# One core, an expert FFN, attention and the FFN again: the FFN's three stages in one block of programs, and another order of loads in attention

### What does this kernel compute?

```python
x = x + 0.5 * ffn(layernorm(x), gate_w, Wg, Wu, Wd, Sg, Su, Sd)
x = x + attention(layernorm(x), wq, bq, wk, bk, wv, bv, wo, bo)
x = x + 0.5 * ffn(layernorm(x), gate_w, Wg, Wu, Wd, Sg, Su, Sd)

# ffn, T = 4096 tokens, E = 16 experts, C = 512 tokens an expert
scores = softmax(flat_x @ gate_w.T, axis=-1).T
topk_weight, topk_idx = top_k(scores, C)
xg = flat_x[topk_idx]
h = gelu(einsum('ecd,eid->eci', xg, Wg)) * einsum('ecd,eid->eci', xg, Wu)
eo = einsum('eci,edi->ecd', h, Wd) * topk_weight[..., None]
out = zeros.at[topk_idx].add(eo) + (gelu(x @ Sg.T) * (x @ Su.T)) @ Sd.T
# attention: 16 heads, chunks of 128 tokens: softmax within each chunk, plus causal
# softmax over the means of the chunks' keys and values; then the output projection
```

### What was edited?

The three blocks of each FFN become one, and no barrier stands between its stages; the semaphores are cleared together at the end. So that all of it fits, tiles are laid over each other: the input blocks of the norm under the tiles of gelu and hidden, the normalized blocks under the shared expert's results, the tiles of routing under the experts' outputs, and one set of eight PSUM banks serves all stages. The shared expert's first unit is computed before the last block's logits, and its down product stands ahead of the last turn of logits. The search for thresholds begins one unit later (`LATE`). The last down product of the shared expert comes after the first expert's first gate and up products, and its result is taken there. The raw weights of the first expert's units 4 to 7 are loaded as the raw tiles come free in the shared stage. In attention, each chunk's shift is loaded ahead of the keys, the keys of one chunk are loaded in each chunk (before, two in the first chunk of a block and none in the last), part of the norm moves from the fourth chunk of a block to the first of the next, and one weight split and one sum of keys move forward in the prologue.

The diff, cut; what is left out moves the same statements into functions.

```diff
+    def run(self, *others):
 
         with self.nc.Block() as block:
             yield block
         with self.nc.Block() as block:
             @block.sync
             def _(sp):
-                for s in self.sems:
-                    sp.sem_clear(s)
+                for m in (self,) + others:
+                    for s in m.sems:
+                        sp.sem_clear(s)
...
-    def __init__(self, nc, m):
+    def __init__(self, nc, m, area, banks):
         self.nc = nc
-        self.GEL = [m.sb(f"gelu{s}", [P, BLK]) for s in range(2)]
-        self.HF = [m.sb(f"h{s}", [P, BLK]) for s in range(2)]
+        self.GEL, self.HF = [[area[:, k, s * BLK:(s + 1) * BLK] for s in range(2)] for k in range(2)]
         self.HP = [[m.sb(f"h_part{k}{s}", [P, BLK], F32R) for k in range(2)] for s in range(2)]
-        self.GP = [m.ps(f"g{s}") for s in range(2)]
-        self.UP = [m.ps(f"u{s}") for s in range(2)]
-        self.OP = [m.ps(f"o{s}") for s in range(2)]
+        self.GP, self.UP, self.OP = [banks[0], banks[2]], [banks[1], banks[3]], [banks[4], banks[5]]
...
+def ffn_prepare(nc, m, con, r, p, hid, x_in, acc, gate, shared_w, table):
+    X = [p.AREA[:, s, :].rearrange("p (t d) -> p t d", d=D) for s in range(4)]
+    XN = p.XN
+    nm = PrepareNorm(m, X, XN)
+    GR = m.sb("gate_raw", [P, DC, E])
+    G = [m.sb(f"gate_part{s}", [P, DC, P], F32R) for s in range(2)]
+    LS = [m.sb(f"logits_t{s}", [P, BLK]) for s in range(2)]
+    TP = [p.BANKS[2 * s:2 * s + 2] for s in range(2)]
+    LP, TL = p.BANKS[4:6], p.BANKS[6:8]
...
+        hid.product(dve, 0, 0)
+        logits(NB - 2)
+        hid.low(dve, 0, 0)
+        logits(NB - 1)
+        dve.wait_ge(lg_ready, NB)
...
+        hid.gelu(act, 0, 0)
+        hid.high(act, 0, 0)
+        logits(NB - 1)
...
+        for b in range(NB):
+            if b == NB - 1:
+                pe.wait_ge(w_lo, US)
+                p.shared_up(pe, 0, None)
+            logits(b)
+            if b + 2 < NB:
+                turn(b + 2)
+            if b > 0:
+                logits_turn(b - 1)
+        pe.wait_ge(ls_ready, NB)
+        p.shared_down(pe, 0)
+        logits_turn(NB - 1)
+    return sync, scalar, vector, tensor
...
+    def sync(sp):
+        sp.wait_ge(p.w_lo, US)
+        sp.dma_start(r.WR[:], expert_w[0:RAW].rearrange("u p w -> p u w")).then_inc(raw_loaded, 16)
...
+        for n in range(1, NB * US):
+            m_, k = n - LATE, n - LATE - SEARCH * US
+            if k >= 0:
+                p.shared_up(pe, n, lambda: step(k))
+            elif m_ > 1:
+                p.shared_up(pe, n, lambda: count(2 * m_ - 3))
+            else:
+                p.shared_up(pe, n, scores_turn if m_ == 1 else None)
+            if n > 1:
+                p.shared_down(pe, n - 1)
+            if 1 <= m_ < SEARCH * US:
+                count(2 * m_ - 2)
...
+        for n in range(1, NB * US):
+            u, m_, k = n % US, n - LATE, n - LATE - SEARCH * US
+            hid.product(dve, n, u)
+            if m_ == 0:
+                dve.wait_ge(sct_mm, 1)
+                sc.step(dve.tensor_copy(SCT, RP[0][:]))
+                compare()
+            elif k < 0:
+                update(2 * m_ - 2)
+                compare()
+            hid.low(dve, n, u)
+            if k >= 0:
+                step(k)
+            elif m_ > 0:
+                update(2 * m_ - 1)
+                compare()
+            if n - SEARCH * US in AT_SPLIT:
+                w = AT_SPLIT.index(n - SEARCH * US)
+                dve.wait_ge(w_hi, w + 1)
+                dve.tensor_tensor(r.W[1][:, US + w, :], r.WR[:, w, :], r.W[0][:, US + w, :].bitcast(F32),
+                                  ALU.subtract).then_inc(w_lo, 1)
...
+def ffn_experts(nc, m, con, r, p, s, hid, acc, expert_w, table):
+    EO = [p.ROUTE[:, q * TPB * D:(q + 1) * TPB * D].rearrange("p (t d) -> p t d", d=D) for q in range(2)]
+    TP = p.BANKS[6:8]
+    N0 = NB * US
...
+                if first(e) and u < RAW:
+                    continue
+                if first(e) and u < 2 * RAW:
+                    sp.wait_ge(p.first_w_lo, u - RAW + 1)
+                at_least(sp, w_lo, n - 2 * RAW + 1)
+                sp.dma_start(WR[:, u % RAW, :], expert_w[bass.ds(n, 1), :, :].rearrange("a p w -> p (a w)")
+                             ).then_inc(raw_loaded[u % RAW], 16)
...
+                    if u == 0 and (q or not first(i)):
+                        weigh(e - 1, 1 - q)
+                    elif u == 0:
+                        p.result(act, NB - 1)
...
+                    up(n, u, q)
+                    if u == 1:
+                        at_least(pe, eo_ready, TPB * e)
+                        if first(i) and not q:
+                            pe.wait_ge(p.y_ready, 2 * NB)
+                    if u or q or not first(i):
+                        down(n - 1, (u - 1) % UE)
+                    else:
+                        p.shared_down(pe, N0 - 1)
...
+        pe.wait_ge(p.first_x_lo, DC)
+        pe.wait_ge(p.first_w_lo, RAW)
+        loop_last(pe, half, body)
+        down(E * UE - 1, UE - 1)
...
+class Passed:
+    def __init__(self, nc, m, r, hid, acc):
+        self.nc, self.r, self.hid = nc, r, hid
+        self.XN = [m.sb(f"xn_or_y{s}", [P, TPB, D]) for s in range(2)]
+        self.ROUTE = m.sb("route_or_out", [P, 4 * BLK])
+        self.w_lo, self.first_w_lo, self.first_x_lo, self.y_ready = (
+            m.sem(n) for n in ("shared_w_lo", "first_w_lo", "first_x_lo", "y_ready"))
+        self.xn_stored = [m.sem(f"xn_stored{s}") for s in range(2)]
+        self.acc_v = acc.rearrange("(t p) c -> p t c", p=P)
+    def shared_up(self, pe, n, between):
+        b, u = n // US, n % US
+        self.hid.up(pe, n, u, [w[:, u, :] for w in self.r.W],
+                    [x[:, :, b * BLK:(b + 1) * BLK] for x in (self.r.XTH, self.r.XTL)], between)
+    def shared_down(self, pe, n):
+        b, u = n // US, n % US
+        if u == 0:
+            at_least(pe, self.y_ready, 2 * b)
+        self.hid.down(pe, n, u, US, [w[:, u, 2 * D:UW] for w in self.r.W])
+    def result(self, act, b):
+        act.wait_ge(self.hid.used, US * (b + 1))
+        if b < 2:
+            act.wait_ge(self.xn_stored[b], 16 * NB // 2)
+        self.r.wait_added(act, b % 2, b // 2)
+        for k in range(2):
+            self.nc.scalar.activation(self.XN[b % 2][:, 2 * k:2 * k + 2, :].rearrange("p t c -> p (t c)"),
+                                      self.hid.OP[k][:], ACT.Copy, scale=0.5).then_inc(self.y_ready, 1)
+    def add(self, pool, b):
+        pool.wait_ge(self.y_ready, 2 * (b + 1))
+        if b == 0:
+            pool.wait_ge(self.r.seeded, 16)
+        pool.dma_start(self.acc_v[:, b * TPB:(b + 1) * TPB, :], self.XN[b % 2][:],
+                       accum_op=ALU.add).then_inc(self.r.added[b % 2], 16)
...
+        m, mp, ms, me = (Memory(nc, ctx, name + n) for n in ("", "p_", "s_", "e_"))
+        r = Resident(m, dma_sems, layer)
+        area = m.sb("x_or_hidden", [P, 4, TPB * D])
+        banks = [m.ps(f"bank{k}") for k in range(8)]
+        hid = Hidden(nc, m, area, banks)
+        p = Passed(nc, m, r, hid, acc)
+        p.AREA, p.BANKS = area, banks
+        prepare = ffn_prepare(nc, mp, con, r, p, hid, x_in, acc, gate, shared_w, table)
+        shared = ffn_shared_and_route(nc, ms, con, r, p, hid, acc, expert_w, table)
+        experts = ffn_experts(nc, me, con, r, p, shared, hid, acc, expert_w, table)
+        block = ctx.enter_context(m.run(mp, ms, me))
+        @block.sync
+        def _(sp):
+            prepare[0](sp)
+            shared[0](sp)
+            experts[0](sp)
...
@@ -1306,14 +1322,12 @@
             load_q(1)
             for n in range(NC):
                 b, j = n // TPB, n % TPB
-                if j == 0 and b + 1 < NB:
-                    if b:
-                        store_k(b + 1)
-                    load_k(b + 1, 0)
+                if j == 0 and b + 1 < NB and b:
+                    store_k(b + 1)
                 if n + 2 < NC:
                     load_shift(n + 2)
-                if j < TPB - 1 and b + 1 < NB:
-                    load_k(b + 1, j + 1)
+                if b + 1 < NB:
+                    load_k(b + 1, j)
                 if j == 0 and b:
                     sp.wait_ge(sem["y_ready"], TPB * b)
                     sp.dma_start(out_v[:, (b - 1) * TPB:b * TPB, :],
@@ -1676,12 +1690,10 @@
                 inter_heads(n)
                 if n == 0:
                     statistics(2)
-                    norm(2)
-                if b + 3 < NB:
-                    if j == 2:
-                        statistics(b + 3)
-                    if j == 3:
-                        norm(b + 3)
+                if j == 0 and b + 2 < NB:
+                    norm(b + 2)
+                if b + 3 < NB and j == 2:
+                    statistics(b + 3)
                 if b + 2 < NB and j == 2:
                     x_means(b + 2)
                 piece(1)
@@ -1714,6 +1726,7 @@
             norm(1)
```

(234 more changed lines are left out.)

687 lines of the change are left out of this document (276 added, 411 removed).

### Where does the old version spend its time?

How to read it: one execution, slowest core, us unless ns; L and a number is a source line. 1 busy time by engine, 2 the same in 40 slices (tenths; PEclk the granted TensorE clock), 3 DMA queues, 4 the chain that set the end, 5 groups by cost and what they waited for, 6 DMA issues and landing times. The chain is left out here.

```text
span 2119.2 us, 36060 instructions
## 1 busy us (share of the span) xinstructions
PE 1936.9 (91%) x12476; PEld 1713.3 (81%) x12476; DVE 1424.8 (67%) x3036; ACT 775.1 (37%) x1354; POOL 443.5 (21%) x353
## 2 busy tenths in 40 slices
PE   5999799999999994799999994899799999999996
PEld 4787688888888884688889984787688888888886
DVE  6775476767777763677667755776477676777763
ACT  6333233333333331344444433533233333333331
POOL 0001132232323232011111110001023223232322
PEclk9999899999999997799999996999899999999998
DMA  7312444454544432734444415512344445454541
GB/s 244 89 26 41 111 110 125 108 123 110 120 112 119 116 85 70 177 105 128 118 124 124 115 39 153 164 27 36 93 115 112 125 105 125 106 121 111 119 113 20
DMA packets 154362, 227.03 MB, mean 107 GB/s; under 512 B 23893, under 2 KB 102293, under 8 KB 154005
## 3 DMA queue, kind: packets, MB, share of 16 engines
q1 hardware_dynamic: 120804, 182.51, 29.8%
q0 software_dynamic: 33024, 43.01, 12.1%
q10 hardware_dynamic: 432, 0.20, 0.0%
HBM read 170.09 MB, written 63.44 MB: 110 GB/s over the span
## 5 line engine op out<-in xcount | busy, mean ns | idle before, releaser
L117 PEld LDWEIGHTS f_e_o<-f_w_part,f_e_h_part 128*128 128x128 f32 x3072 | 406.4, 190 | 29.6 <-DVE f_e_h_part L386 8.8
L117 PE MATMUL f_e_o<-f_w_part,f_e_h_part 128*128 128x256 f32 x3072 | 414.8, 285 | 7.5 <-DVE f_e_h_part L386 7.5
L117 PE MATMUL f_e_g<-f_xth,f_w_part 128*128 128x512 f32 x1024 | 372.7, 405 | 20.7 <-PEq L143 20.7
L363 ACT ACTIVATE f_e_gelu<-f_e_g 128x512 f32<-128x512 f32 x256 | 153.8, 601 | 614.8 <-PE f_e_g L117 614.8
L117 PE MATMUL f_e_u<-f_xth,f_w_part 128*128 128x512 f32 x1024 | 361.9, 394 | 0.0
L370 DVE TENSOR_TENSOR f_e_h<-f_e_gelu,f_e_u 128x512 f32<-128x512 f32 x256 | 175.5, 686 | 261.5 <-ACT f_e_gelu L363 169.6
L996 DVE TENSOR_TENSOR f_w_part<-f_w_raw,f_w_part 128x768 fp32r<-128x768 f32 x248 | 236.3, 953 | 70.0 <-ACT f_w_part L955 70.0
L117 PEld LDWEIGHTS f_e_g<-f_xth,f_w_part 128*128 128x128 f32 x1024 | 194.7, 190 | 57.7 <-issue 21.0
L117 PEld LDWEIGHTS f_e_u<-f_xth,f_w_part 128*128 128x128 f32 x1024 | 193.3, 189 | 43.9
L955 ACT ACTIVATE f_w_part<-f_w_raw 128x768 fp32r<-128x768 f32 x248 | 209.4, 844 | 27.4 <-DMA f_w_raw<-in_expert_w 27.1
L117 PE MATMUL f_e_g<-f_xtl,f_w_part 128*128 128x512 f32 x512 | 203.7, 398 | 0.0
(11 more groups left out here) (230 smaller groups left out, 2944.2 us busy)
## 6 DMA issues: line engine op xcount, KB each, us to landing
f_w_raw<-in_expert_w SPq DMA_DIRECT2D x248, 384.0 KB, 3.1
at_k_stack<-k_rows SPq DMA_DIRECT2D x189, 64.0 KB, 2.5
at_q_stack<-q_rows SPq DMA_DIRECT2D x21, 512.0 KB, 7.5
table<-f_p_xn SPq DMA_DIRECT2D x16, 512.0 KB, 5.2
q_rows<-at_q_part SPq DMA_DIRECT2D x32, 256.0 KB, 2.5
k_rows<-at_k_part SPq DMA_DIRECT2D x32, 256.0 KB, 8.6
f_p_x<-in_x SPq DMA_DIRECT2D x8, 512.0 KB, 6.3
x_after_ffn<-f_s_y POOLq DMA_DIRECT2D x8, 512.0 KB, 6.1
```

The costliest lines, as they stand in the source:

```text
L117: ins = pe.matmul(out, lhs[a], rhs[b], start=first and n == 0, stop=last and n == 2, skip_group_check=True)
L363: self.nc.scalar.activation(self.GEL[u % 2][:], self.GP[u % 2][:], ACT.Gelu).then_inc(self.gelu_done, 1)
```

### How fast was the old version?

| | |
|---|---|
| median of three runs | 2127.76 us |
| the profiled execution, its own time | 2121.29 us |
| its span in the trace | 2119.2 us |
| mean granted TensorE clock | 0.962 |
| PE busy | 1936.9 us (91%) |
| DVE busy | 1424.8 us (67%) |
| ACT busy | 775.1 us (37%) |
| POOL busy | 443.5 us (21%) |

### What did the forecast say?

TensorE was taken to bound the FFNs, with gains at the seams between stages. Seams into the experts 35, into the shared stage 5 and attention 4 make 44 us; 41 kept gives 2087 us, range 2075 to 2102.

### Did it help?

The edit saved 2.7% of the run time.

The changed kernel takes 2072.78 us (median of four runs, 2066.33 to 2073.39), against 2128.48 us before in the same series: the ratio is 0.9727, with a 95% interval of 0.9696 to 0.9757.

The account below looks back on a forecast made before the run.

Parts of the forecast that it names:

- The direction: Whole kernel: faster, chance 0.95; within 0.5%, 0.03; slower, 0.02.
- the largest term: Both FFNs, seams into the experts: early weights and the first expert's products fill the seam, 18 and 17 us.
- the seams into the shared stage: Both FFNs: barrier idle, slow clock and hidden-tile waits go, 9 us; 2 us given back in each, 5 net.
- this stop and its low clock: First FFN's seam into the experts: TensorE awaits splits of late weights, 3.3 us, then loses 1.7 at low clock.
- the attention term: Attention: shifts no longer wait behind keys' loads, 5 us of 6.3 counted, less 1 for the norm: 4 us.
- VectorE's norm standing closer to its reader: Attention: the moved norm stands closer to its reader on VectorE, a cost of 1 us.
- small new waits: Whole kernel: allowance for small new waits, lowering the forecast gain from 44 to 41 us.
- The way to the other side: Attention: keys' loads behind shifts come late in some 28 chunks, 2.5 us each, 70 us: 2157 us; slower 0.02.

### Why was the prediction wrong?

**The direction and the largest term were right.** The change took two barriers out of each FFN, and for the seams into the experts 18 + 17 = 35 us were forecast, with 5 us for the seams into the shared stage. Up to their last matmuls the two FFNs became shorter by 21.8 and 17.7 us, 39.5 together: 36.7 at the seams into the experts, and 2.8 at the seams into the shared stage and in it, where 5 were forecast. That is the main cause of the outcome: with the FFNs changed alone the kernel took 2098.6 us against 2129.9, 31 of the 56 us. It takes two things. TensorE no longer stands still for 10.8 and 9.9 us until a barrier releases it, and the first expert's later weights are loaded in the shared stage. With these loads alone held back until the shared stage is over, the kernel took 2088.1 us instead of 2072.8: TensorE stood still for 7.4 and 8.2 us, as ScalarE and VectorE waited for weights ahead of the gelu and product that were due. In that trace the two FFNs were still 19.1 us shorter than before, of 39.5, by all the rest of the change.

The forecast gave 3.3 + 1.7 us to this stop and its low clock, its size in the kernel before. There TensorE still had the gate and up products of two units to do after the loads were asked for (224.3 to 232.5 us), without the barrier those of one (213.4 to 216.1 us), and so, by the two timelines, the same late load stops it for longer.

**The step that failed is the attention term.** The prediction said that the shift waits behind keys' loads, 6.3 us in all, and counted "5 us, less 1 for VectorE's norm standing closer to its reader": 4 us. Attention became 20.9 us shorter in the trace, and 26 us separate the kernel with the FFNs changed alone (2098.6 us) from the whole change (2072.8 us). Three things were missed:

- The idle time is only about half of what the stops cost. After a gap of 3.01 us near 1005 us TensorE ran at a granted clock of 0.50 for some ten microseconds, the same 58 matmuls began within 11.9 us instead of 8.2, and the time from this chunk's turn of heads to the next was 19.1 us instead of 13.1. Over the 31 spacings between the 32 chunks' turns of heads (the transposing of their head outputs), 14.1 us shorter in all, idle time fell by 6.8 us (23.7 to 16.9) and the time at the low clock from 18.5 us to 0.9. The prediction saw that the clock falls and priced nothing for it here, though it priced 2.4 us for it at the seam into the experts.
- The waits in one trace weren't their size in general. With the old order of SyncE's queue the same attention code took 444.3 us in one trace and 453.4 us in another, with 6.3 and 10.8 us of waits for shifts.
- The prologue wasn't in the sum. In the traces its stretch up to the first turn of heads went from 65.9 to 59.1 us. With the weight split and the sum of keys put back to their old places it took 68.2 us, TensorE waited 2.6 us again for the late split, and the kernel took 2077.5 us, 4.7 more than the changed kernel in another series.

The order of SyncE's queue, with each chunk's shift ahead of the keys' loads, made most of attention's gain. Put alone into the kernel before, it brought 2126.7 us down to 2105.4 (ratio 0.9910, 0.9880 to 0.9940), and with the old order put back into the changed kernel that took 2093.3 us, 20.5 more. A keys' load has to wait some ten microseconds for the stores of keys to land, and the shift stood behind that wait: it went out at 1005.03 us, and in the new order at 991.51. The new order also loads each group of keys in another chunk, and no run takes the two apart.

**The norm brought nothing.** The prediction took off 1 us for VectorE's norm in its new place. With the norm in its old place the 31 spacings took 363.9 us against 364.3, and the kernel 2066.8 us, 6 below the changed kernel's median of another series. Nothing of the gain comes from it; whether it costs something is open.

**A cost was missed in the FFNs.** From the last matmul of the first FFN to the first of attention it takes 28.4 us instead of 25.4, and from the last matmul to the end of the kernel 18.4 instead of 15.7: 5.7 us back. ScalarE's and GpSimd's work in it has the same lengths, and the time lies between the last scatter's issue (801.11 us) and the next stage's first load (813.02 us), 11.9 us against 8.9 before (822.94 to 831.81). What the change put there are the semaphores of all three stages, which SyncE now clears in one series. Every kernel here with the FFNs changed has the longer gap between the first FFN and attention (28.2 to 28.5 us), and the two without the change have 25.4. That the clears are its cause is argued from the code and wasn't tried by itself. The forecast had kept back 3 us for small new waits.

**The way to the other side did not open.** The prediction feared that keys' loads behind the shifts come late in each of some 28 chunks, at 2.5 us each. They are waited for 5.7 us in the whole kernel, 4.2 of them in the prologue, and 5.3 us were waited there before.

Taken together: 39.5 us from the FFNs up to their last matmuls (40 forecast), 20.9 from attention (4 forecast), less 5.7 at the FFNs' ends (not forecast), is 54.7 us between the traces.

### What carries over to other kernels?

In an in-order queue, look for the entry that waits longest before it can be issued, here a load of what a store has just written, and ask what urgent entries stand behind it; the same holds for an engine's own program, where a split of weights that nobody needs yet held up a gelu that was due. Price a stop of TensorE with the time at the low clock that follows it: in the stop looked at here the two were about as large (3.0 us of waiting in a spacing that was 6.1 us longer). When barriers between stages go, bring the next stage's first loads forward too, or the stop only moves behind the seam.

### What did the runs show of the hardware that was not expected?

- The same program in attention took 444.3 us in one kernel and 453.4 us in another, and the waits for shifts had another size in each of three traces with the old order (6.3, 8.0 and 10.8 us). A wait read in one trace isn't its size in general.
- Stops of TensorE were followed by very different times at a granted clock of 0.50. In the kernel before, the gap of 3.01 us near 1005 us was followed by 10.2 us, one of 1.99 us near 1060 us by 3.4 us, and one of 1.34 us near 957 us by none. With the FFNs changed alone a gap of 3.16 us went with 10.2 us and one of 4.57 us with 6.8 us. In the changed kernel waits of 0.64 and 0.73 us left the clock at 1.00 from 975 to 990 us.
- The 12476 matmuls took 1936.9 us of busy time before and 1916.9 us after. A part of the gain thus shows as shorter work and not as less waiting, and a list of waits alone can't hold it.
